# The causal mask of an attention layer, added by VectorE in PSUM in place of a mask matmul

## What was changed

The two mask matmuls of a step go, and the first score matmul of each head starts its bank anew. In their place VectorE adds the mask, kept once in SBUF in float32, to the diagonal blocks of both heads' scores in PSUM, one instruction over 512 columns, and waits for it before it takes the maxima. The split of x for the next batch moves from the step s = 3 to s = 1, on VectorE and on GpSimd, and the pipeline's loop begins one slot earlier for it.

```diff
--- before.py
+++ after.py
@@ -188,6 +188,7 @@
         wk = [k.sb(f"wk{p}", [P, WIDTH], F32R) for p in range(2)]
         wv = [k.sb(f"wv{p}", [P, WIDTH], F32R) for p in range(2)]
         wo = k.sb("wo", [P, PAIRS, P])
+        mask = k.sb("mask", [P, HALF])
         with ExitStack() as staging:
             ks = Scope(nc, staging, layer + "_s")
             sq_, sk_, sv_ = ks.sb("q", [P, 16, P]), ks.sb("k", [P, 16, P]), ks.sb("v", [P, WIDTH])
@@ -203,6 +204,7 @@
 
                 @block.vector
                 def _(dve):
+                    nc.vector.tensor_copy(mask[:, :], c.mask_q[:, 0, :])
                     dve.wait_ge(loaded, 64)
                     n = 0
                     for stage, (high, low), scale in ((sq_[:, :, 0:D], wq, SCALE), (sk_[:, :, 0:D], wk, 1.0),
@@ -226,12 +228,13 @@
         b_t = [k.bank(f"b_t{b}") for b in range(2)]
         b_p, b_o = k.bank("b_p"), k.bank("b_o")
 
+        masked = k.sem("masked")
         (xs_high, xs_ready, qk_done, qk_ready, s_done, top_ready, exp_ready, inv_ready, probs_ready, t_done, pt0_ready,
          pt1_ready, pv_done, o_ready, v_done, v_ready, y_done, y_ready) = (k.sem(n) for n in (
              "xs_high", "xs_ready", "qk_done", "qk_ready", "s_done", "top_ready", "exp_ready", "inv_ready", "probs_ready",
              "t_done", "pt0_ready", "pt1_ready", "pv_done", "o_ready", "v_done", "v_ready", "y_done", "y_ready"))
         block = stack.enter_context(k.block())
-        SLOTS = range(-6, STEPS + PAIRS + PV_LAG)
+        SLOTS = range(-7, STEPS + PAIRS + PV_LAG)
         PASSES = ((0, 0), (0, 1), (1, 0))
 
         V_STEPS, OUT_STEP = (4, 5, 6, 7), 5
@@ -289,15 +292,12 @@
                 hold(pe, qk_ready, n + 1)
                 hold(pe, exp_ready, 2 * (n - 1))
                 banks = [scores[n % 2][:, hh * BANK:(hh + 1) * BANK] for hh in range(2)]
-                for hh in range(2):
-                    nc.tensor.matmul(banks[hh].rearrange("p (b t) -> p b t", t=HALF)[:, 0:4:2, :], c.ident_b[:, :],
-                                     c.mask_q[:, :, :], start=True, stop=True, skip_group_check=True)
                 for qb in range(2):
                     for hh in range(2):
                         rows = slice(hh * D, (hh + 1) * D)
                         last = nc.tensor.matmul(banks[hh][:, qb * HALF:HALF + qb * SEQ],
                                                 qk[n % QK][rows, 0, qb * HALF:(qb + 1) * HALF],
-                                                qk[n % QK][rows, 1, 0:(qb + 1) * HALF], start=False, stop=True,
+                                                qk[n % QK][rows, 1, 0:(qb + 1) * HALF], start=qb == 0, stop=True,
                                                 skip_group_check=True)
                 last.then_inc(s_done, 1)
 
@@ -390,6 +390,10 @@
             def find_top(n):
                 banks = scores[n % 2][:, :].rearrange("p (h t) -> p h t", t=BANK)
                 hold(dve, s_done, n + 1)
+                diagonal = banks.rearrange("p h (b t) -> p h b t", t=HALF)[:, :, 0:4:2, :]
+                nc.vector.tensor_tensor(diagonal, diagonal, mask[:, :].unsqueeze(1).unsqueeze(1).to_broadcast([P, 2, 2, HALF]),
+                                        ALU.add).then_inc(masked, 1)
+                hold(dve, masked, n + 1)
                 hold(dve, exp_ready, 2 * (n - 1))
                 nc.vector.tensor_reduce(top[n % 2][:, 0, :], banks[:, :, 0:HALF], AX.X, ALU.max, negate=True)
                 nc.vector.tensor_reduce(top[n % 2][:, 1, :], banks[:, :, HALF:3 * HALF], AX.X, ALU.max,
@@ -427,7 +431,7 @@
                     copy_second(n - T_LAG)
                 if live_step(n - 1):
                     invert(n - 1)
-                if s == 3 and live_batch(i + 1):
+                if s == 1 and live_batch(i + 1):
                     split_x(i + 1)
 
         @block.gpsimd
```

## What the kernel has to compute

```python
def _L1_attn_ref(x_q, w_q, w_k, w_v, w_o):
    q = jnp.einsum('ntc,hdc->nhtd', x_q, w_q)
    k = jnp.einsum('ntc,hdc->nhtd', x_q, w_k)
    v = jnp.einsum('ntc,hdc->nhtd', x_q, w_v)
    a = jnp.einsum('nhtd,nhsd->nhts', q, k) / math.sqrt(q.shape[3])
    t = a.shape[2]
    causal_forbidden = jnp.arange(t)[:, None] < jnp.arange(t)[None, :]
    a = jnp.where(causal_forbidden[None, None], -jnp.inf, a)
    a = jax.nn.softmax(a, axis=3)
    y = jnp.einsum('nhts,nhsd->nthd', a, v).reshape(a.shape[0], t, -1)
    return y @ w_o
...
x = _layernorm(x + _L1_attn_ref(x, L1_attn_w_q, L1_attn_w_k, L1_attn_w_v, L1_attn_w_o), axis=-1)
```

## Where the time went without the edit

| what | value |
|---|---|
| median of three runs | 4670.02 us (4667.4 to 4671.97) |
| profiled execution: its time, its span | 4656.18 us, 4654.5 us |
| granted TensorE clock, mean of the span | 0.953 |
| this layer's score matmuls, first and last start | 766.8 and 1903.1 us |
| a stretch of the layer, 1000 to 1200 us: busy PE, DVE, ScalarE, GpSimd | 193.24, 94.27, 127.75, 75.06 us |
| granted clock in that stretch | 1.00 |

### Profiler output for the unedited kernel

How to read it: one execution, slowest core, us unless ns; L and a number is a source line. 1 busy time by engine, 2 the same in 40 slices (tenths; PEclk the granted TensorE clock), 3 DMA queues, 4 the chain that set the end, 5 groups by cost and what they waited for, 6 DMA issues and landing times. The chain is left out here.

```text
span 4654.5 us, 85716 instructions
## 1 busy us (share of the span) xinstructions
PE 4143.9 (89%) x30558; PEld 3087.4 (66%) x30558; DVE 2463.8 (53%) x4069; ACT 2458.3 (53%) x5381; POOL 1242.6 (27%) x1311
## 2 busy tenths in 40 slices
PE   4999876999999999786999986999979999999977
PEld 3666544777777776453777763777758888888844
DVE  4666563444444444434555644444435666666655
ACT  2555545666666666553455544444444555555544
POOL 2322201333333333101333320000004444444400
PEclk9999988999999999897999997999988999999989
DMA  3444300000000000002677750000000000000000
GB/s 110 129 123 124 85 2 28 1 1 1 2 1 1 2 1 2 10 0 57 168 181 179 180 132 25 1 0 0 1 21 1 2 1 1 2 1 2 1 5 36
DMA packets 200317, 188.70 MB, mean 41 GB/s; under 512 B 37529, under 2 KB 196840, under 8 KB 199162
## 3 DMA queue, kind: packets, MB, share of 16 engines
q1 hardware_dynamic: 196864, 182.53, 15.2%
q10 hardware_dynamic: 3072, 1.05, 0.1%
HBM read 104.71 MB, written 63.96 MB: 36 GB/s over the span
## 5 line engine op out<-in xcount | busy, mean ns | idle before, releaser
L352 ACT ACTIVATE l1a_probs<-l1a_scores,l1a_top 128x128 f32<-128x128 f32 (+1 forms) x1024 | 423.4, 428 | 5.9 <-DVE l1a_top L395 5.9
L1775 ACT ACTIVATE l2a_pt<-l2a_s_t 128x512 f32<-128x512 f32 x384 | 229.4, 603 | 275.4 <-PE l2a_s_t L1648 275.3
L890 PE MATMUL l2f_b_h<-l2f_act,l2f_wh 128*128 128x512 f32 x1536 | 364.4, 398 | 6.6 <-DVE l2f_act L975 5.3
L445 POOL TENSOR_TENSOR l1a_probs<-l1a_probs,l1a_inv 128x256 f32<-128x256 f32 x256 | 156.8, 613 | 726.0 <-DVE l1a_inv L401 726.0
L890 PEld LDWEIGHTS l2f_b_h<-l2f_act,l2f_wh 128*128 128x128 f32 x1536 | 290.3, 189 | 78.2 <-DVE l2f_act L975 5.7
L1775 ACT ACTIVATE l0a_pt<-l0a_s_t 128x512 f32<-128x512 f32 x384 | 229.7, 600 | 205.5 <-PE l0a_s_t L1648 203.9
L344 ACT ACTIVATE l1a_qk<-l1a_b_p 128x512 f32<-128x512 f32 x256 | 152.9, 597 | 332.3 <-PE l1a_b_p L265 332.3
L1422 POOL TENSOR_TENSOR l3a_raw<-l3a_raw,l3a_rms 128x1024 f32<-128x1024 f32 x64 | 184.7, 2904 | 432.9 <-DVE l3a_rms L1305 432.9
L447 POOL TENSOR_TENSOR l1a_probs<-l1a_probs,l1a_inv 128x512 f32<-128x512 f32 x256 | 266.2, 1040 | 0.0
L1932 POOL TENSOR_SCALAR_AFFINE_SELECT l2a_pt<-l2a_pt 128x512 f32<-128x512 f32 x256 | 162.4, 635 | 375.4 <-ACT l2a_pt L1775 375.4
L1417 POOL TENSOR_TENSOR l3a_sq<-l3a_raw 128x1024 f32<-128x1024 f32 x128 | 239.5, 1891 | 5.9 <-ACT l3a_raw L1230 5.9
(11 more groups left out here) (330 smaller groups left out, 10542.9 us busy)
## 6 DMA issues: line engine op xcount, KB each, us to landing
l2a_dqk<-l2a_qk SPq DMA_DIRECT2D x64, 512.0 KB, 4.1
l2a_qz<-l2a_dqk SPq DMA_DIRECT2D x192, 128.0 KB, 3.5
l2a_kz<-l2a_dqk SPq DMA_DIRECT2D x96, 256.0 KB, 4.4
l0a_qz<-l0a_dq SPq DMA_DIRECT2D x128, 96.0 KB
l0a_kz<-l0a_dk SPq DMA_DIRECT2D x32, 384.0 KB
l0a_dq<-l0a_qk SPq DMA_DIRECT2D x32, 256.0 KB, 2.4
l0a_dk<-l0a_qk SPq DMA_DIRECT2D x32, 256.0 KB, 2.7
l2a_o_c<-l2a_o_raw SPq DMA_DIRECT2D x128, 64.0 KB, 2.5
```

Of the source, the lines that this page charges most:

```text
L352: last = nc.scalar.activation(probs[n % KEPT][:, hh, cols], scores[n % 2][:, hh * BANK + cols.start:hh * BANK + cols.stop], ACT.Exp, bias= ...
L445: nc.gpsimd.tensor_tensor(kept[:, :, 0:HALF], kept[:, :, 0:HALF], scale[:, 0, :].unsqueeze(2).to_broadcast([P, 2, HALF]), ALU.mult)
L890: last = nc.tensor.matmul(b_h[m % 2][:, :], wh[layer_n][wi][:, (m * M + kt) * P:(m * M + kt + 1) * P], act_out[layer_n][xi][:, kt, :], sta ...
L1775: nc.scalar.activation(pt[m % PT][:, u, :, :], s_t[n % 2][:, :].rearrange("p (h t) -> p h t", h=4), ACT.Exp, scale=a.scale).then_inc(exp_r ...
```

## Expected

TensorE set the pace, but the addition would make the loop through DVE and ScalarE bind four plain steps: 2.7 us lost against 2.5 gained, net +0.16 us a period, times 32 batches +5 on 4670: 4675 us, range 4645 to 4708.

## On the chip

Slower: a run takes 1.1% more time than it did.

The changed kernel took 4710.59 us (median of 4 runs, 4709.68 to 4727.79), the kernel before 4668.71 us beside it: a ratio of 1.0114, 95% interval 1.0094 to 1.0134. It is slower by about 1.1%, and just outside the range of the prediction (4645 to 4708 us). The profiled execution has a span of 4709.0 us. In the trace the layer's first score matmul starts at 763.1 us and the last at 1950.3 us, 1187.2 us apart; before it was 1136.3 us. These 50.9 us are nearly all of the 54.5 us by which the span grew.

A forecast was written before the change was run, and what follows sets the result against it.

The forecast's parts named there:

- The loop's length: Second layer's attention, plain steps: the loop through DVE and ScalarE grows from 3.22 us and a 0.05 handover to about 4.0.
- The addition, estimated at 0.69 us: DVE's mask addition over 512 columns, inside the loop: 0.69 us, plus 0.05 for the wait between it and the maxima.
- The loss of the four steps that the loop bounds: Four plain steps of a period of eight, bound by DVE and ScalarE: about 2.7 us more per period, x split included.
- the 0.16 that was written: Net of loss and gain in a period of eight steps: +0.16 us, times 32 batches +5 us on 4670.
- Its way to a faster kernel: Loop 0.15 us shorter than counted, five loop-bound steps a period: about 4650 us; chance of faster by over 0.2%: 0.27.
- The gain of the other four steps: Four steps with a V projection, longer on PE: about 2.5 us gained per period from mask matmuls and x wait.
- the 0.35 us a step: Steps with a V projection: removing the mask matmuls, 0.38 us of PE a step, gains about 0.35 us in most.
- The wait for the low half of x: First V projection waits 1.17 us for GpSimd's low half of x; the earlier split takes this away.

## Afterwards

### Why the prediction was right about the loop and wrong about the other four steps

The forecast was 4675 us, 5 more than before, within 4645 to 4708; the kernel took 4710.59 us beside 4668.71 for the kernel before, a ratio of 1.0114.

- **Main cause.** VectorE took the row maxima of a step only after the reciprocal of the step before, and this closed a serial loop through ScalarE's exponentials. Before, the loop had under 0.2 us to spare beneath TensorE's step of 3.44 us. The mask's addition went into it and made it 3.99 us. With the addition left out of the changed kernel, the loop measured 3.27 us and the kernel took 4591.62 us, 1.6% less than before; so the addition costs about 127 us where it stands, and the mask matmuls and the earlier split of x give back less. With the same work but the reciprocal put behind the next step's addition and maxima, the kernel took 4587.66 us: outside the loop the addition costs nothing that these times can tell, though no kernel with the loop open and no addition was run.
- **The loop's length, forecast 4.0 us, was right.** It measured 3.99 us in the plain steps (4.20 in the one that holds the split of x). The addition, estimated at 0.69 us from instructions over 256 and 384 columns, took 0.67 to 0.70. The Trainium skill, "VectorE: DVE Perf Modes", section "Why PSUM operands drop a tier", caps fp32 operands in PSUM at the slowest mode, 1x. The trace agrees: out of PSUM 256 columns took 0.41 us, 384 took 0.556 and 512 here 0.68, about 1 ns for each further column, while the split of x, 256 columns from SBUF to SBUF, took 0.28.
- **The loss of the four steps that the loop bounds, forecast +2.7 us a period, was about right.** They went from 13.80 to 16.17 us, +2.4. The forecast's own terms, four times 0.57 us and 0.2 for the split, make 2.5 and not 2.7, and 2.7 less a gain of 2.5 is 0.2 and not the 0.16 that was written; both slips are small beside the miss. Its way to a faster kernel counted five such steps; the traces show four.
- **The gain of the other four steps, forecast 2.5 us, is the step that failed.** They went from 22.10 to 20.99 us, a gain of 1.1. The forecast had two terms for them, the mask matmuls and the wait for x, and none for a new wait. The largest part of the miss is such a wait, in the step with the output projection: the projection has to wait for VectorE to copy the last output out of the same bank, and that copy stands behind addition and maxima in VectorE's program. Before, the copy ended 0.15 us ahead of the projection and was hidden; in the changed kernel TensorE sits idle for 0.66 us. With this one copy put ahead of the addition the step fell from 7.63 to 6.70 us, 30 us in 32 batches, and the kernel took 4670.01 us, a ratio of 1.0019 to the kernel before. That is 0.93 us of the 1.4 that were missing; the rest is the next point. That trace's period, 36.24 us, is 0.34 above the 35.90 of before, where the prediction had +0.16.
- **The mask matmuls were worth less than the 0.35 us a step that was put down for them.** Three of the four steps with a V projection became 0.22 to 0.25 us shorter (4.46 to 4.24). Their 0.38 us in the profile is not all time won: the plain steps, too, bound by TensorE alone once the loop was opened, measured 3.21 us against 3.44 with the mask matmuls.
- **The wait for the low half of x, 1.17 us a batch, did go, but with the addition in place that was hardly worth anything.** The split moved by itself took the kernel before to 4626.72 us (0.9932). With the addition, moving it or not made no difference that the times can tell (1.0114 with, 1.0119 without), although without the move the wait grew to about 1.75 us a batch: TensorE spends it in steps that the loop bounds, and by the traces only 0.2 us a period is lost.
- **The clock was missing from the sum.** In six batches the granted clock fell to 0.86 over 8 us around the output projection, whose 16 matmuls took 5.41 us instead of 3.72: about 10 us. Together with the 40 us from the steps, 1.26 us in 32 batches, that makes the 51 us by which the layer grew.

The upper end of the range, 4708 us, left room for 1.2 us a period. The steps alone took 1.26, because of a wait that the sum had no term for, and the clock came on top.

### What to carry to other kernels

When work moves from the busiest engine to an idler one, write down the loop it enters, not the idle share: here VectorE was busy for under half of the time, and the loop through it had 0.2 us to spare. Then go through everything that stands behind the new instruction in that engine's program order and ask which buffer or other engine waits for it, even if only once in eight steps: here a copy that stood behind it cost 30 us. Before such a move is given up, see if the loop can be opened by order alone: putting the reciprocal behind the next step's maxima turned a loss of 1.1% into a gain of 1.6%.

### What the runs showed of the hardware

In the kernel with the loop opened, VectorE's split of x (256 columns, SBUF to SBUF) took 0.86 us instead of 0.28. Its timeline there, and the line's durations over the whole run (min/median/max, in ns), first of this kernel and then of the changed one:

```profile
1235.20 1.04 POOL L451 TENSOR_TENSOR l1a_probs<-l1a_probs,l1a_inv 128x512 f32<-128x512 f32 x1
...
1235.53 0.86 DVE L388 TENSOR_SCALAR l1a_xs<-model_x 128x256 fp32r<-128x256 f32 x1
```

```profile
L388 DVE TENSOR_SCALAR l1a_xs<-model_x x32: 284/856/857, 747.7 to 1775.5; 128x256 fp32r<-128x256 f32 x32
```

```profile
L388 DVE TENSOR_SCALAR l1a_xs<-model_x x32: 263/280/585, 746.0 to 1889.2; 128x256 fp32r<-128x256 f32 x32
```

It started 0.33 us into a GpSimd multiplication and ended 0.15 us after it. The Trainium skill, "SBUF — State Buffer", section "Who interferes with whom", says that VectorE's copies and tensor_scalar operations can run in a mode that takes the port pair shared with GpSimd, and that whichever of the two issues first keeps the pair for its whole instruction while the other is blocked. The trace agrees in that the split ended only after the multiplication, at 1236.39 against 1236.24 us. The addition reads its scores in PSUM and only the mask in SBUF, and it kept its 0.70 us beside GpSimd (1239.13 to 1239.83 us, GpSimd's multiplication from 1238.79 to 1239.83).

A wait for a semaphore of the same engine seems to have had a price too: the maxima started 0.04 us after the addition's end (1218.01 to 1218.05), while the second maxima, with no wait between, started 0.08 us before the end of the first. That is 0.12 us in each step, inside the loop. The first pair also has a value passed from one to the other, and no run leaves the wait out, so the two are not told apart.

The clock's dips appeared in the changed kernel's trace and where its split of x was put back to s = 3, not in the layer's trace of the kernel before, nor from 900 to 1800 us with the output copied first or the loop opened. In the changed kernel TensorE had sat idle for 1.07 and 0.66 us just before; but batches with the same idle times passed without a dip. What tips one batch and not the next stays open, as no run was made for it.
